# A three-stage decoder kernel: the merge and the context passes written out block by block, expert weights prepared earlier, and a deeper output stage

**Profiler page.** How to read it: one execution, slowest core, us unless ns; L and a number is a source line. 1 busy time by engine, 2 the same in 40 slices (tenths; PEclk the granted TensorE clock), 3 DMA queues, 4 the chain that set the end, 5 groups by cost and what they waited for, 6 DMA issues and landing times. The chain is left out here.

```text
span 3003.2 us, 64102 instructions
## 1 busy us (share of the span) xinstructions
PE 2567.5 (85%) x17911; PEld 1559.4 (52%) x17911; DVE 2310.5 (77%) x6780; ACT 2294.5 (76%) x4463; POOL 519.4 (17%) x380
## 2 busy tenths in 40 slices
PE   2999999999999624866649999999999999999993
PEld 1777777777777613642324444444444444444442
DVE  3678677777777565778968888888888888888888
ACT  2778877887888534323449999999999999999992
POOL 2122322232222200100111111111111111111112
PEclk7789878887888755988779999999999999999995
DMA  2000000000000010000021111111111111121112
GB/s 74 13 17 15 11 10 16 15 10 10 17 15 10 16 26 1 0 0 0 0 56 43 52 47 47 51 44 54 42 56 42 56 42 56 42 56 42 56 42 70
DMA packets 182535, 95.98 MB, mean 32 GB/s; under 512 B 22539, under 2 KB 179291, under 8 KB 182491
## 3 DMA queue, kind: packets, MB, share of 16 engines
q1 hardware_dynamic: 182491, 95.45, 11.4%
HBM read 78.10 MB, written 4.73 MB: 28 GB/s over the span
## 5 line engine op out<-in xcount | busy, mean ns | idle before, releaser
L1815 DVE TENSOR_TENSOR c_Hl<-c_HF,c_Hh 128x512 f16<-128x512 f32 x1028 | 679.5, 688 | 158.8 <-ACT c_Hh L1703 141.4
L1699 ACT ACTIVATE c_HF<-c_H,c_b 128x512 f32<-128x512 f32 x1028 | 710.7, 691 | 65.6 <-PE c_H L1638 45.0
L1703 ACT ACTIVATE c_Hh<-c_H,c_b 128x512 f16<-128x512 f32 x1028 | 706.1, 687 | 0.0
L1753 POOL TENSOR_TENSOR c_EX<-c_euler,c_D 128x16 f32<-128x16 f32 x65 | 188.6, 2902 | 1211.6 <-DVE c_D L1788 1211.6
L1636 PE MATMUL c_H<-c_Ch,c_W1h 128*128 128x512 f16 x1028 | 390.2, 380 | 0.0
L1637 PE MATMUL c_H<-c_Cl,c_W1h 128*128 128x512 f16 x1028 | 390.1, 379 | 0.0
L1638 PE MATMUL c_H<-c_Ch,c_W1l 128*128 128x512 f16 x1028 | 390.0, 379 | 0.0
L1647 PE MATMUL c_Y<-c_Hh,c_W2h 128*128 128x512 f16 x1024 | 388.1, 379 | 0.6 <-DVE c_Hl L1815 0.6
L1648 PE MATMUL c_Y<-c_Hh,c_W2l 128*128 128x512 f16 x1024 | 388.1, 379 | 0.0
L1649 PE MATMUL c_Y<-c_Hl,c_W2h 128*128 128x512 f16 x1024 | 388.1, 379 | 0.0
L554 ACT ACTIVATE a_E<-a_T,a_nm 128x128 f32<-128x128 f32 x1024 | 331.2, 417 | 33.2 <-DVE a_nm L642 31.3
(11 more groups left out here) (286 smaller groups left out, 4257.7 us busy)
## 6 DMA issues: line engine op xcount, KB each, us to landing
c_CWB<-c_rows SPq DMA_DIRECT2D x260, 256.0 KB, 4.1
a_QN<-a_QH SPq DMA_DIRECT2D x128, 32.0 KB, 1.8
a_KN<-a_KH SPq DMA_DIRECT2D x128, 32.0 KB, 1.8
out<-d_O SPq DMA_DIRECT2D x16, 256.0 KB, 2.3
a_QN<-a_QL SPq DMA_DIRECT2D x64, 32.0 KB, 1.8
a_KN<-a_KL SPq DMA_DIRECT2D x64, 32.0 KB, 1.8
CUR<-in_ctx SPq DMA_DIRECT2D x1, 1848.0 KB
c_rows<-c_CWR SPq DMA_DIRECT2D x65, 8.0 KB, 1.4
```

Source lines behind the costliest of these rows:

```text
L1699: act.activation(HF[:, k % 4, :], bH[k % 4][:, :], ACT.Gelu_apprx_tanh, bias=b1[:, g % EXPERTS, f:f + 1], scale=1.0 / WSCALE).then_inc(hf_ ...
L1703: act.activation(Hh[:, g % 2, f, :], bH[k % 4][:, :], ACT.Gelu_apprx_tanh, bias=b1[:, g % EXPERTS, f:f + 1], scale=1.0 / WSCALE).then_inc( ...
L1815: dve.tensor_tensor(Hl[:, g % 2, f, :], HF[:, k % 4, :], Hh[:, g % 2, f, :], ALU.subtract)\
```

**Old kernel.**

| | us |
|---|---|
| median of 3 runs | 3006.16 (3005.99 to 3006.22) |
| profiled execution, its own time | 3004.93 |
| profiled execution, span of the trace | 3003.2 |
| attention, start to about | 1039 |
| weights of the second stage, up to the first maximum | 1039 to 1069 |
| first and second linear pass, with the maxima behind them | 1070 to 1126 |
| keys and values | 1127 to 1170 |
| cross attention | 1180 to 1318 |
| hidden maximum | 1328 to 1388 |
| merge | 1389 to about 1525 |
| experts' preparation | 1525 to 1547 |
| routed experts | 1547 to about 2943 |
| output | 2944 to 3003 |

**Reference program.**

```python
def bitnet_linear(x, W, b):
    w_scale = jnp.maximum(jnp.mean(jnp.abs(W)), 1e-05)
    qW = jnp.sign(W) * (jnp.abs(W) > 0.5 * w_scale).astype(W.dtype)
    i_scale = jnp.maximum(jnp.max(jnp.abs(x)), 1e-08) / 127.0
    qx = jnp.clip(jnp.round(x / i_scale), -128.0, 127.0)
    out = jnp.einsum('...i,oi->...o', qx, qW) * (w_scale * i_scale)
    return out + b
...
vis = bitnet_linear(dinov2_features, W_d2v, b_d2v)        # first context pass
image_embeds = bitnet_linear(vis, W_img, b_img)           # second
fused = bitnet_linear(text_embeddings, W_txt, b_txt)
for Wa, ba in ((W_att0, b_att0), (W_att1, b_att1)):
    kv = bitnet_linear(image_embeds, Wa, ba)              # third
    k = jnp.concatenate([kv, kv], axis=-1)
    scores = jnp.einsum('bse,bpe->bsp', fused, k) * inv_sqrt_e
    attn = jax.nn.softmax(scores, axis=-1)
    fused = fused + 0.1 * jnp.einsum('bsp,bpe->bse', attn, k)
avg_img = jnp.mean(image_embeds, axis=1, keepdims=True)
concatenated = jnp.concatenate([fused, jnp.broadcast_to(avg_img, (b, s, e))], axis=-1)
h = jax.nn.relu(bitnet_linear(concatenated, W_f1, b_f1))  # the merge, to a width of 512
return bitnet_linear(h, W_f2, b_f2)                       # and back to 128
```

**Modification.** The three context passes are written out as straight code: each engine's step for a block waits for that block alone, and steps of different blocks are interleaved. The merge stays a loop over two blocks: the inverse scale is multiplied into the relu, whose scale and bias are prepared once, the rounding becomes one instruction without the upper bound of 127, residual plus bias is added up by GpSimd beforehand, the normalization becomes a scaled copy on ScalarE with an offset, and GpSimd writes X back. The loads of W1 and W2 are issued in the block of the fourth maximum and GpSimd splits them during the hidden maximum, in memory that the values used before. The output stage has four blocks in flight; TensorE adds X by a product with the identity, GpSimd copies CUR, ScalarE normalizes. The sum R of the output stage falls away.

```diff
             with nc.Block() as block:
                 @block.vector
                 def _(dve):
-                    with dve.Fori(0, NBLK // 4) as i:
-                        for j in range(4):
-                            hold(dve, spare_dve, m_ok.sem, m_ok.at(i, j - 3))
-                            dve.tensor_scalar(r32[0:src_rows, j, 0:cols].rearrange("p (b d) -> p b d", b=NB),
-                                              src[0:src_rows, bass.ds((i * 4 + j) * NB, NB), :],
-                                              qi[0:src_rows, q:q + 1], MAGIC, ALU.mult, ALU.add).then_inc(r_ok.sem, 1)
-                        for j in range(4):
-                            dve.wait_ge(r_ok.sem, r_ok.at(i, j + 1))
-                            dve.tensor_scalar(qb[0:src_rows, j, 0:cols], r32[0:src_rows, j, 0:cols], MAGIC, 127.0,
-                                              ALU.subtract, ALU.min).then_inc(q_ok.sem, 1)
+                    def scaled(n):
+                        if n >= 4:
+                            dve.wait_ge(t_ps if transposed else m_ps, n - 3)
+                        dve.tensor_scalar(r32[0:src_rows, n % 4, 0:cols].rearrange("p (b d) -> p b d", b=NB),
+                                          src[0:src_rows, n * NB:(n + 1) * NB, :],
+                                          qi[0:src_rows, q:q + 1], MAGIC, ALU.mult, ALU.add).then_inc(r_ok, 1)
+                    def rounded(n):
+                        dve.wait_ge(r_ok, n + 1)
+                        dve.tensor_scalar(qb[0:src_rows, n % 4, 0:cols], r32[0:src_rows, n % 4, 0:cols], MAGIC, 127.0,
+                                          ALU.subtract, ALU.min).then_inc(q_ok, 1)
+                    for n in range(NBLK + 1):
+                        if n < NBLK:
+                            scaled(n)
+                        if n >= 1:
+                            rounded(n - 1)
 
...
                 def _(pe):
-                    with pe.Fori(0, NBLK // 4) as i:
...
-                                pe.wait_ge(q_ok.sem, q_ok.at(i, j + 1))
-                                rhs = qb[:, j, 0:CB4]
-                            pe.matmul(bk[4 + j][:, 0:CB4], QT[weight][0:rhs.shape[0], 0, :], rhs,
-                                      start=True, stop=True).then_inc(m_ps.sem, 1)
+                            pe.wait_ge(t_ok, n + 1)
+                            rhs = qT[0:width, n % 4, 0:CB4]
+                        else:
+                            pe.wait_ge(q_ok, n + 1)
+                            rhs = qb[:, n % 4, 0:CB4]
+                        if n >= 4:
+                            pe.wait_ge(m_ok, n - 3)
+                        pe.matmul(bk[4 + n % 4][:, 0:CB4], QT[weight][0:rhs.shape[0], 0, :], rhs,
+                                  start=True, stop=True).then_inc(m_ps, 1)
+                    for n in range(NBLK + 2):
+                        if n < NBLK and transposed:
+                            columns(n)
+                        if n >= 2:
+                            product(n - 2)
 
...
+                    def result(n):
+                        act.wait_ge(m_ps, n + 1)
+                        act.activation(dst[:, n * NB:(n + 1) * NB, :],
+                                       bk[4 + n % 4][:, 0:CB4].rearrange("p (b c) -> p b c", b=NB),
+                                       ACT.Identity, bias=col[weight][:, :],
+                                       scale=sc[:, jw:jw + 1]).then_inc(m_ok, 1)
+                    for n in range(NBLK + 2):
+                        if n < NBLK and transposed:
+                            columns(n)
+                        if n >= 2:
+                            result(n - 2)
 
         with nc.Block() as block:
...
             def _(dve):
-                dve.sem_inc(kv_ok.sem, kv_ok.credit)
-                with dve.Fori(0, NBLK // 4) as i:
-                    for j in range(4):
-                        dve.tensor_scalar(r32[:, j, 0:CB4].rearrange("p (b d) -> p b d", b=NB),
-                                          IMG[:, bass.ds((i * 4 + j) * NB, NB), :],
-                                          qi[:, 2:3], MAGIC, ALU.mult, ALU.add).then_inc(r_ok.sem, 1)
-                    for j in range(4):
-                        dve.wait_ge(r_ok.sem, r_ok.at(i, j + 1))
-                        dve.tensor_scalar(qb[:, j, 0:CB4], r32[:, j, 0:CB4], MAGIC, 127.0,
-                                          ALU.subtract, ALU.min).then_inc(q_ok.sem, 1)
-                    for j in range(4):
-                        hold(dve, spare_dve, m_ok.sem, m_ok.at(i, j + 1))
-                        for l in range(2):
-                            last = dve.tensor_tensor(KV[l][0:CTX, bass.ds((i * 4 + j) * NB, NB), :],
-                                                     KB[0:CTX, j, l, :, :],
-                                                     att_all[0:CTX, l, :].rearrange("p (a d) -> p a d", a=1)
-                                                     .to_broadcast([CTX, NB, H // 2]), ALU.add)
...
+                def scaled(n):
+                    if n >= 4:
+                        dve.wait_ge(m_ps, n - 3)
...
+                def values(n):
+                    dve.wait_ge(m_ok, n + 1)
+                    for l in range(2):
+                        last = dve.tensor_tensor(KV[l][0:CTX, n * NB:(n + 1) * NB, :], KB[0:CTX, n % 4, l, :, :],
+                                                 att_all[0:CTX, l, :].rearrange("p (a d) -> p a d", a=1)
+                                                 .to_broadcast([CTX, NB, H // 2]), ALU.add)
+                    last.then_inc(kv_ok, 1)
+                for n in range(NBLK + 3):
+                    if n < NBLK:
+                        scaled(n)
+                    if 1 <= n <= NBLK:
+                        rounded(n - 1)
+                    if n >= 3:
+                        values(n - 3)
 
...
@@ -1325,7 +1367,16 @@
                                            ACT.Copy).then_inc(at_ok.sem, 1)
 
 
+        fetched, parts = sem("fetched"), sem("parts")
+        full, high, low = expert_weights(SH)
         with nc.Block() as block:
+            @block.sync
+            def _(sp):
+                sp.dma_start(full[0].rearrange("p (e f) -> p e f", e=EXPERTS), dr["W1"].rearrange("e h f -> h e f"))\
+                    .then_inc(fetched, 16)
+                sp.dma_start(full[1].rearrange("p (e c h) -> p e c h", e=EXPERTS, c=OC),
+                             dr["W2"].rearrange("e (c p) h -> p e c h", p=P)).then_inc(fetched, 16)
             amax(block, 4, FUALL[:, :].rearrange("p (b s) -> p b s", b=B), w=(5,), more=(avg[:, :],))
...
@@ -1339,6 +1390,19 @@
                              .to_broadcast([P, NB, S]), start=False, stop=True)
 
         with nc.Block() as block:
+            @block.gpsimd
+            def _(pool):
+                pool.wait_ge(fetched, 32)
+                for w in full:
+                    pool.tensor_scalar(w, w, WSCALE, 1.0, ALU.mult, ALU.mult).then_inc(parts, 1)
+                pool.wait_ge(parts, 2)
+                for w, hi in zip(full, high):
+                    pool.tensor_copy(hi, w).then_inc(parts, 1)
+                pool.wait_ge(parts, 4)
+                for w, hi, lo in zip(full, high, low):
+                    pool.tensor_tensor(lo, w, hi, ALU.subtract).then_inc(parts, 1)
+                pool.wait_ge(parts, 6)
...
             def _(pool):
                 with pool.Fori(0, NBLK // 2) as i:
                     for j in range(2):
+                        hold(pool, spare_pool, s_ok.sem, s_ok.at(i, j - 1))
+                        pool.tensor_tensor(XF[:, j, :, :], X[:, bass.ds((i * 2 + j) * NB, NB), :],
+                                           bf2_all[:, :].rearrange("p (a h) -> p a h", a=1).to_broadcast([P, NB, H]),
+                                           ALU.add).then_inc(xf_ok.sem, 1)
+                    for j in range(2):
                         pool.wait_ge(var_ok.sem, var_ok.at(i, j + 1))
                         pool.tensor_tensor(rstd[:, j, :], rstd[:, j, :], half[:, :], ALU.pow).then_inc(rstd_ok.sem, 1)
+                    for j in range(2):
+                        hold(pool, spare_pool, n_ok.sem, n_ok.at(i, j + 1))
+                        pool.tensor_copy(X[:, bass.ds((i * 2 + j) * NB, NB), :], R[:, j, :, :]).then_inc(xw_ok.sem, 1)
...
@@ -1429,47 +1505,47 @@
                         j, oc = n // OC, n % OC
 
                         act.wait_ge(h_ps.sem, h_ps.at(i, 2 * OC * nxt + n + 1))
-                        act.activation(HR[:, j, oc, :], bk[oc][:, :], ACT.Relu, bias=bf1[:, oc:oc + 1],
-                                       scale=sc[:, 5:6]).then_inc(hr_ok.sem, 1)
+                        act.activation(HR[:, j, oc, :], bk[oc][:, :], ACT.Relu, bias=hbias[:, oc:oc + 1],
...
                 with act.Fori(0, NBLK // 2) as i:
                     relus(i, 1)
                     for j in range(2):
+                        act.wait_ge(nb_ok.sem, nb_ok.at(i, j + 1))
```

(161 more changed lines are left out.)

161 lines of the change are left out of this document (71 added, 90 removed).

**Outcome.** The edit saved 2.2% of the run time.

The changed kernel takes 2940.07 us (median of 4 runs, 2938.37 to 2942.52) against 3006.19 us (4 runs, 3005.99 to 3010.74): a ratio of 0.9777, 95% interval 0.976 to 0.9794, or 66 us less. Its profiled execution took 2941.26 us with a span of 2939.5 us.

A forecast was written before the change was run, and what follows sets the result against it. One engine, or a loop of waits over several, was taken to set the pace outside the routed matmuls, so all terms add: 11 + 4 + 28 + 14 + 17 = 74 us less, giving 2932 us, between 2914 and 2953.

The forecast's parts named there:

- Keys and values, 11 us forecast: Key and value pass: without ScalarE standing empty while VectorE quantizes four blocks, 27.5 us plus 4 of ramp instead of 43.
- The two linear passes: First two context passes: they lose the same gap, but little of it is ScalarE's; 4 us gained together.
- The merge, 28 us forecast: Merge: two blocks fall from 15.65 us on VectorE to 12.1 on a ring over ScalarE; eight times 3.5 is 28.
- a ring over ScalarE and TensorE: Merge: with VectorE down to about 9.5 us, a ring over ScalarE should bind at 12.1 us for two blocks.
- the forecast's own parts, 5.5, 2.4 and 4: Merge ring: eight relus 5.5 us, eight scaled copies about 2.4, transposes, second products and first hidden chunk about 4.
- The weights, 14 us forecast: Experts' preparation: VectorE's 19.4 us of waiting shrinks by perhaps 5, the 9.4 us of splitting nearly vanish.
- way to end slower: GpSimd beside VectorE stretches merge to 18 us for two blocks, output to 5 for one: 3020 us; slower given 0.02.
- The output stage, 17 us forecast: Output stage: VectorE, full at 7.01 us for two blocks, is relieved; 2.4 a block, 38 instead of 56 us.

**Why the prediction was right or wrong.**

The kernel became 66 us faster, 3006.19 to 2940.07 us, because in the second stage and the output stage one engine set the pace alone, or stood empty while another refilled it, and the change broke up both; it also moved the experts' weights under earlier work. Where the time came from is shown by marks at which all engines meet: 20.3 us from the output stage, 14.4 from the merge, 24.2 from the context passes, and 9.2 net from the expert weights (15.9 gained in their preparation, 6.7 lost in the hidden maximum). The output stage put alone into the old kernel took 42.4 instead of 62.6 us, the context passes alone took the kernel to 2981.9 us; no run has the merge alone, and its gain is read from the traces. The forecast was 74 us, 2932 us. That it came so near is in part luck: two of its terms were off and one cost was missing, and they partly cancelled.

- **Keys and values, 11 us forecast: right, 12.7.** The step was that ScalarE stands empty while VectorE quantizes four blocks. With the written-out code but four blocks to a step again, the stretch went from 41.0 back to 52.4 us. So the order of the steps is the cause, and the other 1.2 us are what is left between that straight code and the old hardware loop.
- **The two linear passes, "little of it is ScalarE's: 4 us together": wrong, 11.5 us.** The gap there was ScalarE's as well. In the trace before, in the first pass, ScalarE waited 1.57 of every 4.99 us, and VectorE had waited for ScalarE's result before it began the four blocks:

```profile
1078.42 1.38 ACT L1103 ACTIVATE b_qT<-b_b 96x308 bf16<-96x308 bf16 x4 [1.57 <-PE b_b L1080]
...
1080.60 1.92 DVE L1065 TENSOR_SCALAR b_r<-CUR,b_qi 77x384 f32 x4 [2.00 <-ACT b_VIS L1109]
...
1083.41 1.38 ACT L1103 ACTIVATE b_qT<-b_b 96x308 bf16<-96x308 bf16 x4 [1.57 <-PE b_b L1080]
```

The forecast had passed over that wait. VectorE did not start a block before ScalarE had stored the result of the block four earlier; the change lets it go on once TensorE has read the buffer. With the written-out code but four blocks to a step the stretches stayed at 22.3 and 23.0 us, and with that one wait put back as well they rose to 26.7 and 26.6 (28.0 and 28.1 before). So dropping the wait is enough without the new order; whether the new order would be enough with the old wait, no run shows.

- **The merge, 28 us forecast: right mechanism, wrong size, 14.4.** A turn is two blocks. VectorE's part fell from 15.65 us a turn to about 9.5 as forecast (in one turn it runs from 1398.28 to 1407.83 us, short waits included, and then VectorE waits for TensorE), and a ring over ScalarE and TensorE took over. But a turn took 13.4 us (seven turns from 1385.13 to 1478.98) and not 12.1 (the forecast's own parts, 5.5, 2.4 and 4, add up to 11.9): the eight scaled copies took 3.20 us instead of 2.4, and the way from them to the next relu 5.06 instead of 4. The second is the clock: TensorE did nothing for 3.6 us ahead of its transposes, and then transposed and multiplied at 0.50, the 1.2 GHz level. With 14 matmuls in that gap whose result nobody reads, the clock was 1.00, the second products took 1.96 instead of 3.57 us, the way 3.06 instead of 5.06, a turn 11.67, and the kernel 2924.7 us. The ends cost the rest: eight turns at 2.24 us less are 17.9 us, and the merge's stretch lost only 14.4. From VectorE's last instruction to the next stage it is 11.9 us instead of 7.8, as normalization, transposes and copies of the last pair now follow it.
- **The weights, 14 us forecast: right there, 15.9, but with a price that the forecast left out.** VectorE's wait at the start of the stage shrank by 7.0 us (5 forecast), and its splitting by 9. But GpSimd's splitting lengthened the hidden maximum from 60.75 to 67.46 us. Two small VectorE steps, over 64 and over 8 columns, stood still while GpSimd's instructions ran (1.89 instead of 0.19 us, and 2.69 instead of 0.17), and the all-reduce at the end started 3.3 us behind VectorE's reduction instead of 0.2. With the weights prepared late again, the stretch was 60.87 us and both steps 0.19 and 0.17. The forecast had GpSimd's work beside VectorE as its way to end slower, but priced it in the merge and the output stage and not here, where GpSimd's instructions are longest (4.04 us each for the subtractions). By the Trainium skill's page "SBUF — State Buffer", section "Who interferes with whom", VectorE and GpSimd share a pair of ports that one of them holds for a whole instruction while the other is blocked; the trace agrees, since the step of 8 columns ended at 1329.69 us and GpSimd's subtraction at 1329.66.
- **The output stage, 17 us forecast: right, 20.3.** VectorE had been full at 3.5 us a block. The forecast took 2.4 a block for the rest, with up to 2.8 for TensorE's addition and transposes at the low clock. A block measured 2.06. TensorE's addition and transposes took about 1.6 of it (0.96 from the start of one to the start of the other, then 0.60), since the clock did not stay low: it was 0.87 over the stage when this stage alone was changed, against 0.50 before, with 27.65 us of TensorE's work in 43 instead of 15.46 in 56. GpSimd's copy and power, forecast at 2.1 together, cycled in 1.68.

The terms that came out larger (7.5 in the linear passes, 1.7, 1.9 and 3.3 us) and those that came out smaller or against it (13.6 in the merge, 6.7 in the hidden maximum) leave 68 us by the stages, 66 by the kernels' medians. The forecast's way to end slower, in which GpSimd's copies and additions stretch a merge turn to 18 us and an output block to 5, did not come about: these took 13.4 and 2.06 us.

**What to carry to other kernels.**

When steps are taken for several blocks at once, look at what the engine that sets the pace does while the others refill, and at which event each buffer's wait names: a wait for a block's final result, where the last reader of the buffer would do, can cost as much as the order (here it was 4.4 of the 5.8 us that the first pass gained, in the order of four blocks to a step). When work is moved off a full engine, follow the ring that takes over and price its TensorE part at the clock after the idle time that the move creates. And work sent to an idle GpSimd belongs beside instructions of VectorE that do not meet it, and away from a step that everyone waits for. Shorter GpSimd instructions should hold VectorE up for less; no run here tried them.

**What the runs showed of the hardware.**

**Between an all-reduce and arithmetic GpSimd stood still for 5.7 to 7.1 us.** The source view of the changed kernel: first the weights' multiply, then, for the all-reduce, the configuration alone (columns: operation, count, duration in ns, first and last start):

```profile
L1397 POOLq MODIFY_POOL_CONFIG  x2: 11/11/11, 1309.0 to 1309.0; - x2
L1397 POOL TENSOR_SCALAR SH<-SH x2: 1892/2812/3731, 1316.1 to 1319.8; 128x2048 f32<-128x2048 f32 x2
```

```profile
L1044 POOLq MODIFY_POOL_CONFIG  x4: 11/11/11, 1067.9 to 1369.6; - x4
```

After the all-reduce the multiply is configured at 1309.0 and begins at 1316.1; for the last all-reduce the configuration comes again at 1369.6 and the work at 1375.3, 3.3 us after VectorE's reduction had ended (1372.03). The merge's first sum, behind that all-reduce, was configured at 1376.8 and began at 1383.7, 6.9 us later. Before the change, with GpSimd unused between the last two all-reduces, the last one began within 0.2 us of that reduction. Not every change of instruction costs this: in the merge a sum began at 1409.20 right behind a copy that had ended at 1409.14, and the all-reduce at 1307.84, behind copies, came 0.15 us after VectorE's reduction. The Trainium skill's page "GPSIMD Engine Reference", section "2.1 Instruction dispatch", puts the load of code at the first call to a freshly loaded GpSimd kernel at about 6 us; the three gaps here, 5.7, 6.9 and 7.1 us, are near it, and that they are such loads is a reading of the trace that no run tested. The first multiply also lasted 3.73 us where the second took 1.89: it met VectorE's cast of 8192 columns, which ended at 1318.1.

**Matmuls whose result nobody reads shortened the kernel by 15 us** (2940.07 to 2924.7; 13.1 in the merge's own stretch, 122.13 to 108.98), since with them TensorE's clock stayed at 2.4 GHz from the merge's first turn on (1.00 from 1380 to 1470 us) and did not fall to 1.2 in each turn.
